# Writing out the attention loop of a two-stage graph layer kernel: 14 iterations as straight code, on one core

## The chip, the cores and the metric

The kernel runs on one core of one Trainium2 chip. The time is device microseconds (us) of one execution, from a median of 3 runs; lower is better. A profile of one execution of the kernel before was taken as well, and all rows below come from it. In the rows the engines are called PE (TensorE, matmuls), PEld (the weight loads of the same engine), DVE (VectorE), ACT (ScalarE), POOL (GpSimd) and SP (SyncE, which here issues the DMAs). An engine's name with a q behind it is its sequencer: the part that reads the instruction stream, computes registers, branches and waits for semaphores. L308 is line 308 of the kernel.

## The reference

There are 32 batches of 256 nodes with 512 features. Each batch is normalised and clipped at zero, goes through two attentions with 8 heads of 64 features (nodes to edges, then edges to nodes, each with a mask from the adjacency matrix), and then through a feed-forward layer.

```python
h = jnp.maximum(_layernorm(x, axis=-1), 0.0)          # x: (32, 256, 512)
...
eq, nk, nv = lin(pe, n2e_q), lin(pe, n2e_k), lin(pe, n2e_v)
edge_features = _attn(eq, nk, nv, n2e_mask)
edge_features = _ln(edge_features + pe, norm1_g, norm1_b)
nq = lin(pe, e2n_q)
ek, ev = lin(edge_features, e2n_k), lin(edge_features, e2n_v)
node_updates = _attn(nq, ek, ev, incidence_matrix)
node_features = _ln(pe + node_updates, norm2_g, norm2_b)
h = jax.nn.gelu(lin(node_features, ffn_w1), approximate=False)
out = _ln(node_features + lin(h, ffn_w2), norm3_g, norm3_b)
...
x = x + out
```

Every product is made of f32 numbers split into a high and a low part, so that one product is three matmuls (or two, for the scores and the weighting of the values).

## The kernel before, in words

The program has two parts, one after the other. `attention_part` does both attentions of all 32 batches and leaves the node features in `node_rows` in memory; `feed_forward_part` reads them in 16 passes of 512 rows.

The unit of the attention part is a half: one attention (`att` 1 or 2) of one batch. A half runs over its 8 heads `u`. For each head TensorE makes the scores (`scores`, L623 and L624), transposes the probabilities of the head before (L632) and weighs the values of the head before that (L648, L649); after each second head it transposes the finished heads (L659). Between these it does the projections of a later half, its `side`, in 8 groups `j` that are spread over the heads: two groups of transposes (L590), four groups for queries and keys and two for values (L562 to L564). ACT makes the exponentials (L767) and the high parts, DVE the masked maxima (L899), the low parts (L867, L880, L887, L906) and the row statistics, POOL the masks and the residual sums, SP the DMAs. A half with `ahead` also loads and normalises the input of a batch to come, which gives DVE the extra work of `x_moments`.

Each engine has its own program, written by the same function `schedule`, which calls `do_setup`, `do_half`, `do_project` and `do_drain` in one order for all engines. The engines meet only through semaphores that count up over the whole run and are never reset; a wait is for a number such as `h.head0 + u + 1`. `schedule` does a few halves as straight code, then a loop of 14 iterations with 4 halves each (`second_half` and `first_half` for `par` 0 and 1), then the last halves as straight code again: first four halves of the very kind that the loop has, of which the last two are without `ahead`, then one more and the last projection and half. Each engine has its own loop counter and its own branch; there is no barrier at the loop's end. In the loop the batch number is an expression of the loop's register, so that the number in a wait and the address of a DMA are computed by register instructions of each sequencer. `at_least` leaves a wait out when its number is a constant that is not positive. In the straight code before and behind the loop the batch is a plain number, and so are the waits and addresses.

The feed-forward part has the same form: `schedule` there (L1129) runs 6 iterations of two passes in a loop with registers. The attention loop's own line is L308.

Of the kernel before, what the change touches and what calls it, by code (L numbers as in the profile page):

```python
# [13 lines left out]
B, N, D, H = 32, 256, 512, 8  # L14
# [137 lines left out]
def first_half(k, par, before=True, side=True, ahead=True):  # L152

    return Half(1, k, par, 2 * k - 1,
                before=Half(2, k - 2, par, 2 * k - 2) if before else None,
                side=Side(2, k - 1, 1 - par) if side else None, ahead=ahead)


def second_half(k, par, side=True, ahead=True):

    return Half(2, k, par, 2 * k + 2,
                before=Half(1, k + 1, 1 - par, 2 * k + 1),
                side=Side(1, k + 2, par) if side else None, ahead=ahead)
# [9 lines left out]
def attention_part(nc, x, adj, adj_t, w, columns, bv1_row, bv2_row, peeled_rows, node_rows, feed):  # L173


    with ExitStack() as ctx:
# [124 lines left out]
        def schedule(do_setup, do_project, do_half, do_drain, loop):  # L301

            do_setup()
            start = Half(1, 0, 0, 0, side=Side(1, 1, 1), ahead=False)
            do_half(start)
            do_half(Half(1, 1, 1, 1, before=start, ahead=False))
            do_project(Side(2, 0, 0))
            with loop(0, (B - 4) // 2) as i:  # L308
                for par in (0, 1):
                    do_half(second_half(2 * i + par, par))  # L310
                    do_half(first_half(2 * i + par + 2, par))
            do_half(second_half(B - 4, 0))
            do_half(first_half(B - 2, 0))
            do_half(second_half(B - 3, 1, ahead=False))
            do_half(first_half(B - 1, 1, ahead=False))
            end = second_half(B - 2, 0, side=False, ahead=False)
            do_half(end)
            do_project(Side(2, B - 1, 1))
            last = Half(2, B - 1, 1, 2 * B - 1, before=end, ahead=False)
            do_half(last)  # L320
            do_drain(last)
# [4 lines left out]
        def _(sp):  # L326
# [138 lines left out]
            def drain(h):  # L465
                store_node(h)

            schedule(setup, project, half, drain, sp.Fori)

        @block.gpsimd  # L470
        def _(pool):
# [78 lines left out]
            def drain(h):  # L550
                residual(h)
                row_power(h)

            schedule(setup, project, half, drain, pool.Fori)

        @block.tensor
        def _(pe_eng):
# [170 lines left out]
            def drain(h):  # L728
# [4 lines left out]
                transpose_heads(h, PAIRS - 1)  # L733

            schedule(setup, project, half, drain, pe_eng.Fori)

        @block.scalar
# [705 lines left out]
```

How the kernel before makes its waits and increments, by code:

```python
def at_least(engine, semaphore, value):  # L166
    if isinstance(value, int) and value <= 0:
        return
    engine.wait_ge(semaphore, value)
# [167 lines left out]
            def store_pe(batch, par):  # L338
                sp.wait_ge(s_pe, batch + 1)
                hold(sp, s_passed["sp"])
                sp.dma_start(peeled_rows[bass.ds(batch * N, N), :].rearrange(
                    "(t p) d -> p t d", p=P), pe[par][:, :, :]).then_inc(s_pe_stored, 16)
# [1 line left out]
            def store_node(half):  # L344
                sp.wait_ge(s_ln, half.pos + 1)
                hold(sp, s_passed["sp"])
                for t in range(NT):
                    sp.dma_start(node_rows[bass.ds(half.batch * N + t * P, P), :].rearrange(
                        "p (c n) -> p c n", c=PAIRS), rows[half.slot][:, :, t * P:(t + 1) * P]).then_inc(s_node, 16)
                sp.wait_ge(s_node, (half.batch + 1) * 16 * NT)
                hold(sp, s_passed["sp"])
# [1 line left out]
            def cross_queries(side):  # L353
                sp.wait_ge(s_hi, side.first + 5)
                hold(sp, s_passed["sp"])
                for a in range(2):
                    own, other = slice(a * HD, (a + 1) * HD), slice((1 - a) * HD, (2 - a) * HD)
                    sp.dma_start(q_cross[side.slot][other, a::2, :].bitcast(F32),
                                 q_hi[side.slot][own, a::2, :].bitcast(F32)).then_inc(s_q_crossed, 16)
# [137 lines left out]
            def residual(h):  # L498
                pool.wait_ge(s_rows, (h.pos + 1) * PAIRS)
                pool.wait_ge(s_inv, h.pos + 1)
```

## Time and profile before

| | us |
|---|---|
| time, median of 3 runs | 3678.41 (3674.8 to 3679.8) |
| the profiled execution, span from its first to its last instruction | 3680.4 |
| TensorE busy in the span (matmuls) | 3480.0 (95%) |
| DVE busy | 2471.8 (67%) |
| ACT busy | 1805.2 (49%) |

The span is that of the one profiled execution, and no other time is known of that execution; the runs were taken apart from it. TensorE is busy nearly all the time, DVE two thirds of it over the whole span. The attention part takes about the first 2200 us, the feed-forward part the rest.

### The profile page before, as it was taken

The page shows a single profiled execution, that of the slowest core. Times are in us where ns is not written, and L with a number is a line of the kernel's source. Part 1 is how long each engine was busy: PE and PEld are TensorE (multiplying, and loading weights), DVE is VectorE, ACT ScalarE, POOL GpSimd, SP SyncE. Part 2 cuts the span into 40 slices and gives each one's busy share as a digit, 9 for nine tenths or more (in the row PEclk, how much of TensorE's full clock was granted, in tenths as well). Part 3 has the DMA queues.
Part 4 walks back from the last instruction along what each step waited for, and adds up shares of the span by engine and source line. Part 5 has one row for each costly group of instructions (what it writes and reads, how often), then busy time and mean ns, then how long its engine had stood idle before and what let it go on. Part 6 is the DMA issues. An engine that isn't in the chain of part 4 may idle for free. (4 is left out here: it accounts for less than half of the span.)

```text
span 3680.4 us, 66870 instructions
## 1 busy us (share of the span) xinstructions
PE 3480.0 (95%) x21800; PEld 3124.5 (85%) x21800; DVE 2471.8 (67%) x5757; ACT 1805.2 (49%) x4510; POOL 1128.9 (31%) x893
## 2 busy tenths in 40 slices
PE   7899999999999999999999967999999999999998
PEld 6789989899888998989989956888888888888886
DVE  6788888888888888888888862444444444444443
ACT  5677777777777777777777751111111111111110
POOL 1233323333223332333323222333333333333334
PEclk8999999999999999999999978999999999999999
DMA  3122121221222212112122131000000000000000
GB/s 118 44 61 60 48 64 56 58 63 50 62 56 58 62 46 67 56 53 68 50 62 56 51 110 66 35 35 35 34 34 34 34 34 34 34 34 34 34 35 23
DMA packets 147470, 188.50 MB, mean 51 GB/s; under 512 B 9024, under 2 KB 90944, under 8 KB 147136
## 3 DMA queue, kind: packets, MB, share of 16 engines
q1 hardware_dynamic: 147136, 184.34, 16.3%
q8 instruction: 173, 2.83, 0.3%
q14 instruction: 161, 1.32, 0.1%
HBM read 100.43 MB, written 50.33 MB: 41 GB/s over the span
## 5 line engine op out<-in xcount | busy, mean ns | idle before, releaser
L562 PE MATMUL proj_ps<-matrices 128*128 128x256 f32 (+1 forms) x2560 | 824.3, 322 | 57.5 <-DVE k_both L880 42.5
L564 PE MATMUL proj_ps<-matrices 128*128 128x256 f32 (+1 forms) x2560 | 782.7, 306 | 0.0
L563 PE MATMUL proj_ps<-matrices 128*128 128x256 f32 (+1 forms) x2560 | 782.5, 306 | 0.0
L1309 ACT ACTIVATE hid<-hid_ps,b_c 128x512 f32<-128x512 f32 x256 | 176.6, 690 | 1175.4 <-PE hid_ps L1245 1175.4
L1341 DVE CAST hid_hi<-hid 128x512 fp32r<-128x512 f32 x256 | 155.3, 607 | 795.3 <-ACT hid L1309 795.3
L562 PEld LDWEIGHTS proj_ps<-matrices 128*128 128x128 f32 x2560 | 489.3, 191 | 84.8 <-issue 36.3
L564 PEld LDWEIGHTS proj_ps<-matrices 128*128 128x128 f32 x2560 | 489.7, 191 | 21.9
L563 PEld LDWEIGHTS proj_ps<-matrices 128*128 128x128 f32 x2560 | 491.1, 192 | 11.5
L767 ACT ACTIVATE probs<-scores_ps,neg_max 128x256 f32<-128x256 f32 x1024 | 475.7, 473 | 24.4 <-DVE neg_max L899 13.0
L776 ACT ACTIVATE probs_t_hi<-probs_t_ps 128x512 fp32r<-128x512 f32 x512 | 304.7, 595 | 349.7 <-PE probs_t_ps L632 349.7
L899 DVE CUSTOM_DVE_ANT_0 scores_ps<-scores_ps,mask 128x256 f32<-128x256 f32 x1024 | 413.8, 445 | 63.9 <-PE scores_ps L624 59.2
L906 DVE TENSOR_TENSOR probs_t_lo<-probs_t_ps,probs_t_hi 128x512 fp32r<-128x512 f32 x512 | 353.9, 691 | 137.0 <-ACT probs_t_hi L776 129.2
L1243 PE MATMUL hid_ps<-z_t_hi,matrices 128*128 128x512 f32 x1024 | 401.2, 392 | 4.1 <-DVE z_t_lo L1323 2.5
L1257 PE MATMUL out_ps<-matrices,hid_hi 128*128 128x512 f32 x1024 | 401.1, 392 | 0.1
L1245 PE MATMUL hid_ps<-z_t_hi,matrices 128*128 128x512 f32 x1024 | 399.6, 390 | 0.0
L1244 PE MATMUL hid_ps<-z_t_lo,matrices 128*128 128x512 f32 x1024 | 399.5, 390 | 0.0
L1259 PE MATMUL out_ps<-matrices,hid_lo 128*128 128x512 f32 x1024 | 398.5, 389 | 0.0
L1258 PE MATMUL out_ps<-matrices,hid_hi 128*128 128x512 f32 x1024 | 398.5, 389 | 0.0
L623 PE MATMUL scores_ps<-k_both,q_cross 128*128 128x256 f32 x1024 | 286.7, 301 | 43.8 <-issue 43.8
L632 PE MATMUL probs_t_ps<-ident,probs 128*128 128x128 f32 x2048 | 311.0, 275 | 0.0
L510 POOL TENSOR_TENSOR rows<-rows,inv_sums 128x512 f32<-128x512 f32 x128 | 132.8, 1058 | 538.5 <-DVE rows L916 538.5
L478 POOL TENSOR_SCALAR mask<-adj_raw 128x512 bf16<-128x512 f32 x64 | 123.9, 1936 | 550.0 <-DVE neg_max L899 487.4
(103 smaller groups left out, 7283.2 us busy)
## 6 DMA issues: line engine op xcount, KB each, us to landing
q_cross<-q_hi SPq DMA_DIRECT2D x128, 256.0 KB, 3.9
pe<-x SPq DMA_DIRECT2D x32, 512.0 KB, 4.1
pe_rows<-pe SPq DMA_DIRECT2D x32, 512.0 KB, 3.2
pe_again<-pe_rows SPq DMA_DIRECT2D x32, 512.0 KB, 3.9
node_rows<-rows SPq DMA_DIRECT2D x64, 256.0 KB, 2.7
z<-node_rows SPq DMA_DIRECT2D x16, 1024.0 KB, 5.7
xr<-x SPq DMA_DIRECT2D x16, 1024.0 KB, 7.7
out<-xr SPq DMA_DIRECT2D x64, 256.0 KB, 2.0
```

The source lines that it names most:

```text
L562: mm(out, stat_hi, mov_hi, start=first, stop=False)
L563: mm(out, stat_hi, mov_lo, start=False, stop=False)
L564: return mm(out, stat_lo, mov_hi, start=False, stop=last)
L767: last = act.activation(probs[:, t, :], scores_ps[u % 2][:, t * N:(t + 1) * N], ACT.Exp, bias=neg_max[:, u % 2, t:t + 1], scale=-1.0, accu ...
L899: last = dve.tensor_tensor_reduce(s, s, mask[h.slot][:, t, :], -SCALE, 3e38, ALU.add, ALU.min, neg_max[:, u % 2, t:t + 1])
L906: dve.tensor_tensor(probs_t_lo[:, :, :].rearrange("p t n -> p (t n)"), probs_t_ps[u % 2][:, :], probs_t_hi[:, :, :].rearrange("p t n -> p ...
L1243: mm(o, feed.w1(0, d, f), z_t_hi[:, d, :], start=d == 0, stop=False)
L1244: mm(o, feed.w1(0, d, f), z_t_lo[:, d, :], start=False, stop=False)
L1245: last = mm(o, feed.w1(1, d, f), z_t_hi[:, d, :], start=False, stop=d == DC - 1)
L1257: mm(o, hid_hi[f % 2][:, s], feed.w2(0, f), start=f == 0, stop=False)
L1258: mm(o, hid_hi[f % 2][:, s], feed.w2(1, f), start=False, stop=False)
L1259: last = mm(o, hid_lo[f % 2][:, s], feed.w2(0, f), start=False, stop=f == FT - 1)
```

## The change

The register loop of the attention part becomes a Python loop, so that all 14 iterations are written out for each of the five engines. The loop variable is now a plain number: waits are for constants, DMA addresses are constants, and the register instructions and branches of L308 are no longer in the program. The halves, their order on every engine, the tiles and the DMAs are the same. The loop of the feed-forward part stays.

```diff
             do_half(start)
             do_half(Half(1, 1, 1, 1, before=start, ahead=False))
             do_project(Side(2, 0, 0))
-            with loop(0, (B - 4) // 2) as i:
+            for i in range((B - 4) // 2):
                 for par in (0, 1):
                     do_half(second_half(2 * i + par, par))
                     do_half(first_half(2 * i + par + 2, par))
```

The first place is TensorE's order at the end of an iteration. Before, the last matmuls of the fourth half are followed by the loop's register instruction and branch, and what follows in the program are the halves behind the loop:

```order
L648 MATMUL heads_ps<-probs_t_hi,v 128x256
L649 MATMUL heads_ps<-probs_t_lo,v 128x256
L648 MATMUL heads_ps<-probs_t_hi,v 128x256
L649 MATMUL heads_ps<-probs_t_lo,v 128x256
L629 REGISTER_ALU
L632 MATMUL probs_t_ps<-ident,probs 128x128 x4
L308 REGISTER_ALU
L308 COMPARE_AND_BRANCH
L623 MATMUL scores_ps<-k_both,q_cross 128x256
L624 MATMUL scores_ps<-k_both,q_hi 128x256
```

Now, at the end of the first of the 14 written-out iterations, the same matmuls are followed by the scores of the next iteration's first half:

```order
L648 MATMUL heads_ps<-probs_t_hi,v 128x256
L649 MATMUL heads_ps<-probs_t_lo,v 128x256
L648 MATMUL heads_ps<-probs_t_hi,v 128x256
L649 MATMUL heads_ps<-probs_t_lo,v 128x256
L632 MATMUL probs_t_ps<-ident,probs 128x128 x4
L623 MATMUL scores_ps<-k_both,q_cross 128x256
L624 MATMUL scores_ps<-k_both,q_hi 128x256
L623 MATMUL scores_ps<-k_both,q_cross 128x256
L624 MATMUL scores_ps<-k_both,q_hi 128x256
L590 MATMUL proj_ps<-ident,pe 128x128 x8
```

So on TensorE nothing moved but the register instructions and the branch, which are gone.

The second place is DVE in the first half of the loop, from the row statistics of head 4 to the low part of the keys of head 5 (`k_both`, the second group of keys), which TensorE's next projection group waits for. Before:

```order
L930 REGISTER_ALU
L932 BN_AGGR row_mv<-row_stats 128x2
L933 REGISTER_ALU
L934 TENSOR_SCALAR row_var<-row_mv 128x2
L895 REGISTER_ALU
L899 ISA scores_ps,neg_max<-scores_ps,mask 128x256
L899 ISA neg_max 128x1
L899 ISA scores_ps,neg_max<-scores_ps,mask 128x256
L899 ISA neg_max 128x1
L863 REGISTER_ALU
L880 SCALAR_TENSOR_TENSOR k_both<-proj_ps,n2e_k_b_col,k_both 64x256 x4
```

Now:

```order
L932 BN_AGGR row_mv<-row_stats 128x2 x2
L934 TENSOR_SCALAR row_var<-row_mv 128x2
L899 ISA scores_ps,neg_max<-scores_ps,mask 128x256
L899 ISA neg_max 128x1
L899 ISA scores_ps,neg_max<-scores_ps,mask 128x256
L899 ISA neg_max 128x1
L880 SCALAR_TENSOR_TENSOR k_both<-proj_ps,n2e_k_b_col,k_both 64x256 x4
```

Four register instructions are gone between the same DVE operations, in the same order.

## Rows read from the trace of the kernel before

**Rows 1.** The page: busy time, then TensorE in 40 slices of the span.

```profile
PE 3480.0 (95%) x21800; PEld 3124.5 (85%) x21800; DVE 2471.8 (67%) x5757; ACT 1805.2 (49%) x4510; POOL 1128.9 (31%) x893
...
PE   7899999999999999999999967999999999999998
```

**Rows 2.** Windows: the loop's 14 iterations, then the four written-out halves behind it.

```profile
core 0: us, PE busy (x) PEld busy (x) DVE busy (x) ACT busy (x) POOL busy (x), PEclk, DMA share, GB/s
140.98:1982.08 1841.10, 1759.21 (x13441) 1678.05 (x13440) 1581.74 (x4196) 1356.25 (x3636) 560.21 (x475) 0.99 0.20 57
1982.08:2109.34 127.26, 124.67 (x963) 118.88 (x962) 111.15 (x295) 95.20 (x259) 39.42 (x33) 1.00 0.17 49
```

**Rows 3.** TensorE's waits inside the loop: total us, times, longest.

```profile
PE proj_ps L562 <- DVE k_both L880: 39.9, 56, 0.7
PE scores_ps L623 <- issue: 39.0, 13, 3.4
PE proj_ps L590 <- DVE matrices L887: 0.6, 1, 0.6
```

**Rows 4.** All instructions of L308, the loop's branches: ns minimum/median/maximum, first and last start.

```profile
L308 PEldq COMPARE_BRANCH  x14: 83/3422/3940, 268.4 to 1981.3; - x14
...
L308 ACTq COMPARE_BRANCH  x14: 40/45/45, 269.8 to 1982.7; - x14
...
L308 DVEq COMPARE_BRANCH  x14: 60/68/68, 270.3 to 1983.2; - x14
```

**Rows 5.** Timeline around one of the 13 loop ends: start us, us, engine, line.

```profile
1457.38 0.22 ACT L767 ACTIVATION_READ_ACCUMULATOR probs<-scores_ps,neg_max 128x1 f32 x1
...
1459.19 0.38 PE L623 MATMUL scores_ps<-k_both,q_cross 128*128 128x256 f32 x1 [3.26 <-issue]
...
1460.11 0.43 DVE L899 CUSTOM_DVE_ANT_0 scores_ps<-scores_ps,mask 128x256 f32<-128x256 f32 x1 [2.69 <-PE scores_ps L624]
```

**Rows 6.** Timeline at the loop's exit, where the branch is not taken.

```profile
1981.73 0.60 PE L632 MATMUL probs_t_ps<-ident,probs 128*128 128x128 f32 x4
...
1982.08 0.36 PE L623 MATMUL scores_ps<-k_both,q_cross 128*128 128x256 f32 x1
```

**Rows 7.** Windows: the half behind three loop ends; two halves behind the loop.

```profile
272.70:306.00 33.30, 32.59 (x240) 31.35 (x241) 25.85 (x67) 21.78 (x59) 7.75 (x7) 0.95 0.21 58
...
1722.10:1753.85 31.75, 31.01 (x240) 29.77 (x241) 25.64 (x69) 21.69 (x59) 7.76 (x7) 1.00 0.23 62
1853.00:1886.30 33.30, 32.59 (x241) 31.37 (x241) 25.88 (x69) 21.82 (x59) 7.77 (x7) 0.95 0.21 58
1982.08:2013.85 31.77, 31.18 (x243) 29.73 (x242) 27.47 (x73) 23.50 (x65) 9.66 (x8) 1.00 0.26 76
2013.85:2045.83 31.98, 31.18 (x243) 29.72 (x242) 28.96 (x79) 24.83 (x67) 10.40 (x9) 1.00 0.15 43
```

**Rows 8.** Two windows of 3.35 us, just behind one loop end and next.

```profile
1327.75:1331.10 3.35, 3.35 (x18) 3.35 (x17) 2.02 (x6) 1.20 (x2) 0.00 (x0) 0.50 0.42 116
1331.20:1334.55 3.35, 3.35 (x31) 3.35 (x30) 2.07 (x6) 2.37 (x7) 0.00 (x0) 1.00 0.35 119
```

**Rows 9.** TensorE's waits in the first two halves behind the loop.

```profile
PE proj_ps L562 <- DVE k_both L880: 1.3, 2, 0.7
```

**Rows 10.** Instruction fetches by DMA, packets, MB and share: in the loop's window.

```profile
q8 instruction: 138, 2.26, 0.5%
```

**Rows 11.** The same in the window of the four written-out halves.

```profile
q8 instruction: 8, 0.13, 0.4%
```

**Rows 12.** All DMA queues in 2678 to 3430 us, inside the feed-forward loop.

```profile
q1 hardware_dynamic: 13632, 26.22, 9.3%
```

**Rows 13.** TensorE's branch of the feed-forward loop, and one iteration's window.

```profile
L1129 PEldq COMPARE_BRANCH  x6: 76/212/243, 2589.7 to 3482.3; - x6
...
2589.70:2768.20 178.50, 178.23 (x803) 147.31 (x801) 78.10 (x115) 27.65 (x40) 59.59 (x42) 1.00 0.10 35
```

## The prediction

> **What bounds the kernel now.** I read the page first, then the loop as a window, TensorE's waits inside it, the branches of the loop's line, and last the written-out halves behind the loop. The page shows TensorE busy for 95% of the span and in all slices of the attention part but the ends [rows 1], so only what TensorE loses can come back. The loop's 14 iterations take 1841.1 us, 131.5 each. The four halves behind it have the same matmuls in the same order, but plain numbers and no branch, and take 127.3 [rows 2]. So the trace of before already holds a sample of the code that the change writes 14 times.
>
> What the loop loses is seen in TensorE's waits [rows 3]: 39.9 us in 56 waits, one for each half, on DVE's low part of the keys, and 39.0 us in 13 waits marked "issue", which means that nothing in the profile was waited for. There are 13 taken branches in 14 iterations. TensorE's sequencer needs 3.4 us (median) for a taken branch and 0.083 us for the last one, which is not taken; ACT's and DVE's branch records are 45 to 68 ns [rows 4]. At one loop end ACT has had no work since 1457.6 us, TensorE starts at 1459.19 after 3.26 us of nothing, and DVE's first maxima wait 2.69 us for TensorE [rows 5]: everybody stands behind this branch. At the exit the same scores start inside TensorE's running sequence, with no gap [rows 6]. So the gap is the taken branch and not data that come late.
>
> The gap has a second cost. Of the 13 halves behind a taken branch, 8 take 33.3 us and 5 take 31.7; three are shown. The slower ones have TensorE busy for 32.6 instead of 31.0 us, with a mean granted clock of 0.95 instead of 1.00 [rows 7]. Looked at closely, the clock stands at 0.50 (1.2 GHz) for some 3.4 us just behind the gap, with 18 matmuls in 3.35 us, and then at 1.00 (2.4 GHz) with 31 in as long [rows 8]. TensorE had done nothing before it fell. Behind the exit, with no gap, the clock is 1.00 in each half shown [rows 7].
>
> **The change, part by part.**
>
> *The branch.* 13 taken branches go: 39.0 us of idle TensorE [rows 3]. ACT, DVE, POOL and SP lose their branches too; at 45 to 68 ns each they lie beside TensorE's work and I cost them at nothing. If one of them had its own stall, it would lie under TensorE's 3.3 us now, and show only when that is gone; the exit [rows 6] says nothing of a taken branch on them, but written-out code has none.
>
> *The clock.* With no gap it should not fall: 8 times 1.6 us (32.6 less 31.0) is 12.8 us. Bounds: 0 if the fall has another cause, 12.8 if all of it is the gap's. I take 12.8, since the falls stand behind gaps.
>
> *Register instructions.* Four of them go between two DVE operations in the stretch shown above. DVE's low part of the keys is what TensorE waits for, 0.71 us a half in the loop (39.9 over 56), and 1.3 us in two halves behind the loop (one `second_half`, one `first_half` with `ahead`, as in the loop) [rows 9]. So 28 pairs would wait 36.4 us instead of 39.9: 3.5 us back. Bounds: 0 (the two halves are chance) and 39.9 (the wait ends altogether). I take 3.5, because the nearest row is that of the very code. TensorE's and ACT's register instructions lie under work that is queued.
>
> *Sum.* 39.0 + 12.8 + 3.5 = 55.3 us. A second way checks it: the two halves behind the loop take 31.77 and 31.98 us [rows 7], so an iteration of two such pairs takes 127.5, and 14 take 1785.0. The wait of 0.6 us behind the first projection [rows 3] stays: 1785.6 instead of 1841.1, which is 55.5 less. I use two pairs and not the window of four halves (127.3), since its last two lack the moments of `ahead` on DVE.
>
> *What is late next.* DVE is busy for 1581.7 us in the loop [rows 2], 113.0 an iteration; against 127.5 that is 89%, so it loses its slack at the loop's end but not its place behind TensorE. The row that bears on a build-up is the half of 31.98 us [rows 7]: with the one before it, it follows the last three halves of the loop without a branch between, and the wait has not grown [rows 9].
>
> *The profiled execution and the median.* Its span is 3680.4 us, 2.0 over the median of 3678.41. 3680.4 less 55.5 is 3624.9, and less 2.0 gives **3622.9 us**, 1.5% under before. A measurement of this kernel can tell about 0.2% (7.4 us) from no change.
>
> **The rivals.**
>
> *The clock falls anyway (4%).* For it: one cannot see in rows what the clock reacts to, and 5 of 13 gaps had no fall. Against: full clock in the halves without a gap [rows 7]. Then 55.5 less 12.8 is gained: 3635.7 us.
>
> *The gap is not the branch's (2%).* If TensorE's sequencer only seemed to branch while the first scores' data were late, the wait would stay at the same 13 places, and only 3.5 us come back: 3674.9, no change that can be measured. Against it stand the exit without a gap [rows 6] and the 0.083 us of the branch not taken [rows 4]. The Trainium skill ("Advanced Engine Details and Errata", section "Control Flow Timing") gives a compare-and-branch as about 108 ns; by that page 14 of them are an estimated 1.5 us, and the kernel would come to 3676.9. The trace disagrees with it for TensorE's taken branch in this loop (3422 ns) and is nearer to it for the other engines (45 to 68 ns).
>
> *DVE's wait ends altogether (3%).* The catch-up in fewer register instructions grows over an iteration, and the 36.4 us go as well: 3586.5 us. Against: behind the loop the wait is still 1.3 us in two halves [rows 9].
>
> *The feed-forward loop starts to stall (3%).* Its branch takes 0.212 us when taken, and no instruction is fetched there in 750 us [rows 12, 13], while the attention loop fetches 138 blocks [rows 10]. So the body of the feed-forward loop, some 800 matmuls and as many weight loads, stays where it is fetched to, and that of the attention loop, 960 and 960 [rows 2], does not. The change moves the feed-forward code to other places; if it then fits no longer, its 5 taken branches cost 3.0 us each (39.0 over 13) and the clock 8/13 of 1.6, together 20 us: 3642.9. The Trainium skill ("Runtime: NRT & Kernel Launch", section "Instruction fetch mechanics") gives TensorE room for 2048 instructions in blocks of 256. By that page the attention loop's 1920 leave an estimated 128 for waits, registers and unaligned ends, and the other's 1600 an estimated 448, which speaks against this rival; the trace agrees so far that the one is fetched anew and the other is not, and no row shows the place of a block.
>
> *Slower: straight code starves (3%).* TensorE now reads 14 times as much program, once. The mechanism would be a stall where a fetched block ends and the next one is not there, at TensorE's sequencer. For it: a branch to code that was not there costs 3.4 us [rows 4]. Against: the four halves behind the loop cross 8 blocks [rows 11], and in the first two TensorE waits for DVE alone [rows 9]. Written out, the loop has 14 times 8, so 112 blocks, fewer than the 138 fetched now [rows 10]. At 3.0 us a stall the gain is used up at the 19th (55.5 over 3.0), and from there the kernel is slower; with a quarter of the blocks, 28, it is 28 times (3.0 + 1.0 for the clock) or 112 us, less 55.5: 3735 us.
>
> **How the numbers follow.** The forecast as summed has 85%, its own range 3618 to 3629: the third term may double or be nothing, 3.5 us either way, and the runs of before lie within 3.6 us under their median and 1.4 over it. To it come 4, 2, 3, 3 and 3%. The range 3617 to 3636 holds the first case and the one with the clock, 8 in 10 at the least. Faster by over 0.2%: 85 + 4 + 3 + 3 = 95%; within: 2%; slower: 3%.
>
> **What would show it.** No branch of L308 on any engine; no wait "issue" before the scores of L623 from 141 us on; 14 stretches of four halves with 127.5 us each; granted clock 1.00 in every half from the first written-out iteration to the drain; TensorE's busy time at 3467 us (3480.0 less 12.8); TensorE's wait for the keys still at 56 places with 0.6 to 0.7 us; instruction blocks on the first queue down by about 26 in the attention part (138 to 112); the feed-forward part unchanged. The prediction is wrong if "issue" waits stand at other places, if DVE's wait grows from half to half, or if the feed-forward branches take 3 us.

## The result and the profile after

The kernel with the attention loop written out takes 3618.87 us (median of 4 runs, 3617.67 to 3619.58), against 3678.2 us for the kernel before, 59.3 less. The ratio is 0.9836, with a 95% interval of 0.9822 to 0.9850. The profiled execution has a span of 3617.7 us, 62.7 less than before.

The page after: busy time, TensorE and its granted clock in 40 slices, and the instruction queues.

```profile
PE 3459.9 (96%) x21800; PEld 3105.6 (86%) x21800; DVE 2465.0 (68%) x5757; ACT 1799.7 (50%) x4510; POOL 1128.1 (31%) x893
...
PE   6899999999999999999999849999999999999997
...
PEclk8999999999999999999999979999999999999999
...
q8 instruction: 145, 2.38, 0.3%
q14 instruction: 108, 0.88, 0.1%
```

The windows of the same 14 iterations and of the first two halves of the second iteration, which answer to [rows 2, 7]:

```profile
141.27:1920.99 1779.72, 1745.72 (x13442) 1664.47 (x13440) 1574.53 (x4196) 1350.76 (x3636) 559.97 (x475) 1.00 0.20 58
268.79:300.57 31.78, 31.19 (x243) 29.73 (x242) 27.30 (x73) 23.43 (x65) 9.68 (x8) 1.00 0.27 76
300.57:332.34 31.77, 31.18 (x244) 29.73 (x242) 28.96 (x79) 24.85 (x67) 10.39 (x9) 1.00 0.14 42
```

TensorE's waits in the 14 iterations (us in total, times, longest), which answer to [rows 3]:

```profile
PE proj_ps L562 <- DVE k_both L880: 30.6, 56, 0.6
PE proj_ps L590 <- DVE matrices L887: 0.6, 1, 0.6
```

The stretch went from 1841.1 to 1779.7 us, 61.4 of the span's 62.7. Its three parts can be read off: the 39.0 us of "issue" waits are gone, TensorE's busy time fell from 1759.2 to 1745.7 (13.5 us, the clock), and the wait for DVE's keys fell from 39.9 to 30.6 (9.3 us). Together that is 61.8. The forecast took as its sample two halves behind the loop, 31.77 and 31.98 us; two halves of the same kinds in the stretch now take 31.78 and 31.77. There is no instruction left on L308, and the feed-forward loop's branch on TensorE is as it was:

```profile
L1129 PEldq COMPARE_BRANCH  x6: 76/208/229, 2527.3 to 3419.6; - x6
```

### The profile page after: what moved, and what is told of

Same layout as the page of the kernel before. It is cut to its first block and busy times, and to the rows that moved or that the text cites. A ratio compares the mean times of both kernels' runs of the same rounds, so it can differ in the third digit from the quotient of the medians.

```text
span 3617.7 us, 61881 instructions
## 1 busy us (share of the span) xinstructions
PE 3459.9 (96%) x21800; PEld 3105.6 (86%) x21800; DVE 2465.0 (68%) x5757; ACT 1799.7 (50%) x4510; POOL 1128.1 (31%) x893
## 5 line engine op out<-in xcount | busy, mean ns | idle before, releaser
L1198 POOL TENSOR_TENSOR rstd<-var,neg_half 128x4 f32<-128x4 f32 x16 | 16.3, 1017 | 854.7 <-DVE var L1357 854.7
```

## The experiments

In each kernel of the first seven experiments a single engine, or a few, has the loop or the written-out code. `schedule` gets the loop from each engine's program, so that can be chosen for one engine alone. Times are compared with the kernel before, run again on the same chip (3681 to 3683 us there). An edit that adds lines shifts the line numbers; the names of the tiles stay.

```diff
+            def iteration(i):
+                for par in (0, 1):
+                    do_half(second_half(2 * i + par, par))
+                    do_half(first_half(2 * i + par + 2, par))
+
+            if loop is None:
+                for i in range((B - 4) // 2):
+                    iteration(i)
+            else:
+                with loop(0, (B - 4) // 2) as i:
+                    iteration(i)
...
-            schedule(setup, project, half, drain, pe_eng.Fori)
+            schedule(setup, project, half, drain, None)
```

**TensorE alone written out** (the edit as shown).

> Only TensorE's 14 iterations are written out; DVE, ACT, POOL and SP keep the register loop. Theory (the gain is TensorE's taken branch with its fetch, and the clock that falls behind the gap; DVE's register instructions set a third, small term): 39.0 us of branches and 12.8 us of clock come back, DVE's wait stays at about 39.9 us in 56 places, so 3678.2 less 51.8 is 3626 us. Rival (the other engines' taken branches stall as well and were hidden under TensorE's): TensorE now waits for them at 13 places for 1 to 3 us, which gives 3640 to 3665 us. Rival (the gain comes from constant waits on all engines): under 20 us, 3660 or more.

Measured: 3683.42 us, ratio 1.0004 (0.9995 to 1.0013). Nothing came back, so the first theory fell. The first rival had the 13 waits right; they came at its upper end, 3.0 us each, and with them no gain at all, where it had 3640 to 3665 us. TensorE's waits from 141 to 1960 us:

```profile
PE proj_ps L569 <- DVE k_both L887: 39.6, 55, 0.7
PE proj_ps L569 <- DVE matrices L874: 39.3, 13, 3.1
```

The 13 waits marked "issue" are now 13 waits for DVE, with the same sum. The timeline around one of them shows who is late, and the branch records of the loop's line show how short the profile has these branches:

```profile
1457.14 0.22 ACT L774 ACTIVATION_READ_ACCUMULATOR probs<-scores_ps,neg_max 128x1 f32 x1
...
1458.83 0.28 PE L631 MATMUL scores_ps<-k_both,q_hi 128*128 128x256 f32 x1
1459.35 1.09 ACT L751 ACTIVATE matrices<-proj_ps 128x512 fp32r<-128x512 f32 x2 [1.99 <-issue]
...
1460.54 0.43 DVE L906 CUSTOM_DVE_ANT_0 scores_ps<-scores_ps,mask 128x256 f32<-128x256 f32 x1 [3.36 <-issue]
...
1462.10 0.36 PE L569 MATMUL proj_ps<-matrices 128*128 128x256 f32 x1 [2.99 <-DVE matrices L874]
```

```profile
L317 ACTq COMPARE_BRANCH  x14: 40/45/45, 265.6 to 1985.0; - x14
...
L317 DVEq COMPARE_BRANCH  x14: 60/68/68, 266.1 to 1985.5; - x14
```

DVE stood for 3.36 us and ACT for 1.99 us with nothing that the profile says they waited for, just behind branches whose records last 0.07 and 0.05 us. On these two engines the record of a branch ends before its cost begins. In the kernel before the same stalls lay under TensorE's, at the same moment. Its trace shows them in the register instruction that opens the loop's body (FUSED_REGOPS on the loop's line), which waits for no semaphore. These are the loop's records at the loop end of [rows 5]:

```profile
L308 ACTq COMPARE_BRANCH  x1: 45/45/45, 1456.3 to 1456.3; - x1
...
L308 DVEq COMPARE_BRANCH  x1: 68/68/68, 1456.8 to 1456.8; - x1
L308 PEldq FUSED_REGOPS  x1: 59/59/59, 1458.8 to 1458.8; - x1
L308 ACTq FUSED_REGOPS  x1: 68/68/68, 1459.6 to 1459.6; - x1
L308 DVEq FUSED_REGOPS  x1: 74/74/74, 1459.6 to 1459.6; - x1
```

ACT goes on 3.2 us and DVE 2.8 us after its branch, both later than TensorE. Over the 13 loop ends it is 3.1 to 3.3 us on ACT and 2.8 to 3.6 on DVE, but 0.2 to 0.3 on POOL and SP. DVE's wait behind the loop's end was put down to TensorE's scores [rows 5], though DVE could have started at most half a microsecond earlier. In the run with TensorE alone written out the granted clock fell behind the gap as well, at 10 of the 13 places, and TensorE has no branch there.

**DVE alone, ACT alone written out** (`None` for that engine).

> Only DVE's iterations are written out. Theory (DVE's register instructions make its low part of the keys late): TensorE's wait for it falls from 39.9 to about 31 us, the 13 branch gaps and the clock falls stay, so about 9 us less, 3669 us. Rival (the wait's length comes from ACT or from the gaps themselves): no change, 3678 us, wait still 39 us or more.

> Only ACT's iterations are written out. Theory (the wait is set by DVE's register instructions): nothing, 3678 us, TensorE's wait for the keys still 39 us or more. Rival (ACT's register instructions delay the high part, which DVE needs first): 5 to 9 us less, 3669 to 3673 us, and the wait falls to about 31 us.

Measured: DVE 3676.91 us, ratio 0.9986 (0.9977 to 0.9995); ACT 3675.97 us, ratio 0.9987 (0.9978 to 0.9996). The branch gaps stayed in both (41.3 and 38.5 us in 13 waits). TensorE's wait for the keys, of DVE's kernel first and of ACT's second:

```profile
PE proj_ps L569 <- DVE k_both L887: 35.1, 55, 0.7
```

```profile
PE proj_ps L569 <- DVE k_both L887: 35.2, 55, 0.6
```

One of the 56 waits lies behind the window, so it is the single wait that compares: 0.71 us before (39.9 over 56), 0.64 in both kernels, 4 us over 56 waits. Both of my theories named DVE alone; the loop's form costs this wait something on both engines, half on each.

**All but TensorE written out.**

> DVE, ACT, POOL and SP written out, TensorE alone keeps the loop. Theory: the 13 taken branches on TensorE stay at 3.4 us each, with 39 us of idle time marked issue and 8 or so clock falls; only DVE's wait shrinks by about 9 us, 3669 us. Rival (constant waits and addresses on the other engines are the gain, or the gap waits for them): 30 us or more come back, 3648 us or less.

Measured: 3673.93 us, ratio 0.9972 (0.9958 to 0.9985): 7.5 us less, where the theory had about 9. The waits:

```profile
PE scores_ps L630 <- issue: 39.5, 13, 3.4
PE proj_ps L569 <- DVE k_both L887: 30.2, 55, 0.6
```

The wait for the keys is 0.55 us each, down by the two halves together, and the 13 gaps are there in full. TensorE's own branch holds the core alone as well as DVE's and ACT's did.

**Three written out; ACT alone with the loop; DVE alone with the loop.** In the second and third all other engines are written out.

> TensorE, DVE and ACT written out; SP and POOL keep the register loop and its branches. New theory, after the run with TensorE alone: TensorE, DVE and ACT each stall some 3 us after their own taken branch, at the same moment, so that the gap goes only when all three are written out. It expects the whole gain here: no gap, clock 1.00, 62 us less than before. Rival (SP's or POOL's branch holds the core next): gaps of 1 to 3 us at 13 places stay, 20 to 50 us less gain.

> ACT alone keeps the loop, all others are written out. New theory: ACT's first instruction after its branch comes 3.1 us late, the projections' high parts are late for DVE, and TensorE waits about 2 us at 13 places for them (26 us) with some clock falls behind it (up to 13 us): 25 to 40 us over the written-out kernel. Rival (the records of ACT's branch, 45 ns, are its whole cost): within 3 us of the written-out kernel.

> DVE alone keeps the loop, all others are written out. New theory: DVE's first instruction after its branch comes 3.5 us late, later than ACT's, so TensorE waits about 3 us at 13 places (39 us), with clock falls (about 13 us) and DVE's own register instructions (about 5 us): 50 to 57 us over the written-out kernel, nearly all of the gain lost. Rival (the records of DVE's branch, 68 ns, are its whole cost): only the 5 us of register instructions are lost.

Measured: three written out 3619.25 us, ratio 0.9830 (0.9814 to 0.9847), the whole gain, while SP and POOL still branch back 13 times, with no stall behind it (0.2 to 0.3 us to the next register instruction). ACT alone with the loop 3648.1 us, ratio 0.9909 (0.9892 to 0.9926), so 29 us over that. DVE alone with the loop 3676.13 us, ratio 0.9985 (0.9975 to 0.9995), 57 us over it. TensorE's waits, with ACT's loop first and with DVE's loop second:

```profile
PE proj_ps L569 <- DVE k_both L887: 35.4, 56, 0.7
PE proj_ps L569 <- DVE matrices L874: 20.5, 13, 1.6
```

```profile
PE proj_ps L569 <- DVE matrices L874: 37.2, 13, 3.0
PE proj_ps L569 <- DVE k_both L887: 35.0, 55, 0.6
```

With ACT's loop the 13 gaps are 1.6 us long and the clock stays at 1.00 in the whole stretch; 20.5 us of gaps and 4.5 of the longer wait for the keys nearly make up the 29; the rest lies in TensorE's busy time in the stretch (1748.2 against 1745.1 us). With DVE's loop the gaps are 2.9 us, the clock fell behind 9 of the 13, and nearly all of the gain is lost, as the new theory had it.

**Seven iterations of eight halves** on all engines.

```diff
-            with loop(0, (B - 4) // 2) as i:
-                for par in (0, 1):
-                    do_half(second_half(2 * i + par, par))
-                    do_half(first_half(2 * i + par + 2, par))
+            with loop(0, (B - 4) // 4) as k:
+                for i in (2 * k, 2 * k + 1):
+                    for par in (0, 1):
+                        do_half(second_half(2 * i + par, par))
+                        do_half(first_half(2 * i + par + 2, par))
```

> All engines keep a loop, of 7 iterations with 8 halves each, so 6 taken branches instead of 13. Theory: each taken branch costs the gap (3.0 us) and the clock behind it (about 1.0 us on the mean), the register instructions stay: 7 times 4.0 is 28 us less than before. Rival (the gain comes from constants in waits and addresses): no change. Rival (a longer body makes each refetch longer): less than 20 us.

Measured: 3658.54 us, ratio 0.9934 (0.9917 to 0.9951), 24 us less where 28 were expected. The waits and the branch:

```profile
PE proj_ps L563 <- DVE k_both L881: 40.0, 56, 0.7
PE scores_ps L624 <- issue: 18.2, 6, 3.3
```

```profile
L308 PEldq COMPARE_BRANCH  x7: 76/3378/3840, 395.4 to 1958.5; - x7
```

Half of the branches, half of the gap (20.8 us less), at the same price each: a body twice as long costs no more at its end. The clock gave back almost nothing, where 7 us were reckoned: it fell behind all 6 gaps, not behind 8 in 13, and some falls lasted longer, so that TensorE's busy time in the stretch is 1757.4 us against 1759.2 before:

```profile
140.20:1959.26 1819.06, 1757.44 (x13441) 1676.33 (x13440) 1581.90 (x4196) 1355.29 (x3636) 560.11 (x475) 0.99 0.21 57
```

The wait for the keys is still 40.0 us with half of the branches. So the 9 us of this wait over the written-out kernel's 30.6 do not come from the branches but from what else the loop's form brings to every half; what the edit takes away besides the branches are the register instructions.

**A gap without a branch**, in the written-out kernel. The copies write a tile that nothing reads. `gap` is called behind iterations 0 to 12; TensorE's is shown first, then ACT's.

```diff
+            def gap(i):
+                pe_eng.wait_ge(s_gap, 8 * (i + 1))
...
+            def gap(i):
+                act.wait_ge(s_probs_t, 8 * (4 * i + 6) - 1)
+                for n in range(8):
+                    if i or n:
+                        act.wait_ge(s_gap, 8 * i + n)
+                    act.activation(spare[:, :], ident[:, :], ACT.Copy).then_inc(s_gap, 1)
```

> The written-out kernel with a gap and no branch: behind each of the first 13 iterations ACT makes eight small copies, one after the other, and TensorE waits for the last. Theory (the clock falls because TensorE stands idle): with gaps of some 3 us, half or more of the 13 places show a granted clock of 0.50 behind the gap, and the kernel is 13 times the gap and some 10 us of clock slower than the written-out one, about 3668 us. Rival (the branch or its fetch lowers the clock): clock 1.00 at all 13 places, about 3658 us.

Measured: 3695.32 us, ratio 1.0036 (1.0022 to 1.0050). The gaps came out at 4.2 us instead of 3, 55.1 us in 13 waits, which is 16 of the 27 us of the miss. The windows just behind the first and the last of them show the clock, as it does at all 13:

```profile
272.95:276.30 3.35, 3.35 (x18) 3.35 (x16) 2.10 (x6) 1.19 (x2) 0.00 (x0) 0.50 0.48 182
1870.30:1873.65 3.35, 3.35 (x19) 3.35 (x17) 2.11 (x6) 1.20 (x2) 0.00 (x0) 0.50 0.48 177
```

The profiled span is 76.9 us over that of the written-out kernel; less the 55.1 of gaps, 21.8 remain for 13 falls, 1.7 each. So the clock falls behind an idle TensorE without any branch; without these gaps the same written-out code keeps 1.00 in the whole stretch.

**A body that fits.** TensorE alone keeps the loop, and inside it two of the three matmuls of every projection product are left out (only high by high is made).

```diff
+                if looping[0]:
+                    return mm(out, stat_hi, mov_hi, start=first, stop=last)
                 mm(out, stat_hi, mov_hi, start=first, stop=False)
                 mm(out, stat_hi, mov_lo, start=False, stop=False)
                 return mm(out, stat_lo, mov_hi, start=False, stop=last)
```

> TensorE alone keeps the loop, and inside the loop two of the three matmuls of each projection product are left out, so that the body has 640 matmuls and 640 weight loads instead of 960 and 960. The time is not comparable. Theory (TensorE's branch stalls because its code has been overwritten and is fetched anew): the branch record falls from 3.4 us to 0.2 us, as in the feed-forward loop, no wait marked issue stands behind it, and the first queue fetches next to nothing between the second and the last iteration. Rival (the branch stalls by its place in the program, or by the waits behind it): 3 us and more stay.

Measured: 3572.69 us in a single run, not comparable. The loop's branch on TensorE, the first queue between 300 and 1800 us, and then the branch of the feed-forward loop, whose code was not touched:

```profile
L320 PEldq COMPARE_BRANCH  x14: 76/208/234, 265.9 to 1869.7; - x14
```

```profile
q8 instruction: 1, 0.02, 0.0%
```

```profile
L1142 PEldq COMPARE_BRANCH  x6: 83/3550/3768, 2478.4 to 3372.8; - x6
```

In the same window the kernel with TensorE alone in the full loop fetched 113 packets there and branched in 3.5 us. With the shorter body it is one packet and 0.21 us, and no wait is marked issue: the branch stalls because its code has to be fetched anew. From one branch to the next TensorE's trace has 2116 records in the full loop, about 1480 in the shortened one and 1688 in the feed-forward loop. And by chance the run made the feed-forward loop do what one of my rivals feared: at another place in the program the same code is fetched anew at each loop end, with 3.55 us a branch. From 2500 to 3300 us the first queue has 39 packets there, against 1 in the kernel after.

**The feed-forward loop made too long**, attention written out.

```diff
-            with loop(1, PASSES // 2 - 1) as i:
-                do_pass(2 * i, 0, i)
-                do_pass(2 * i + 1, 1, i)
+            with loop(0, (PASSES // 2 - 2) // 2) as k:
+                for i in (2 * k + 1, 2 * k + 2):
+                    do_pass(2 * i, 0, i)
+                    do_pass(2 * i + 1, 1, i)
```

> Attention written out; the feed-forward loop has 3 iterations of 4 passes instead of 6 of 2. Theory (a body that is too long is fetched anew): its 2 taken branches cost 3 us and more on TensorE with a clock fall of up to 1.6 us each, where 5 taken branches cost 0.2 us hidden: 6 to 9 us over the written-out kernel, 3625 to 3628 us. Rival (the feed-forward branch is cheap for another reason, such as the work queued around it): 3619 us.

Measured: 3619.48 us, ratio 0.9831 (0.9815 to 0.9848): the rival's number. The branch is slow, as the theory had it, and yet costs next to nothing. Its records, and the timeline of TensorE around one of the two:

```profile
L1129 PEldq COMPARE_BRANCH  x3: 76/3474/3863, 2704.5 to 3419.8; - x3
```

```profile
2704.19 1.03 PE L1232 MATMUL t_ps<-ident,z 128*128 128x128 f32 x8
2704.98 0.48 PE L1258 MATMUL out_ps<-matrices,hid_hi 128*128 128x512 f32 x1
...
2707.57 0.39 PE L1260 MATMUL out_ps<-matrices,hid_lo 128*128 128x512 f32 x1
2708.79 0.49 PE L1244 MATMUL hid_ps<-z_t_hi,matrices 128*128 128x512 f32 x1 [0.83 <-issue]
```

The sequencer reaches the branch at 2704.5 us with 3.4 us of matmuls already handed to the array, which run until 2708.0. Of 3.9 us of branch 0.83 are left as a gap. In the attention loop little was queued: at the loop end of [rows 5] the sequencer reached its branch at 1454.9 us, and the last matmul ended at 1455.9.

**Both loops written out**: attention as in the change, and `for i in range(1, PASSES // 2 - 1)` in place of the feed-forward loop.

> Attention and feed-forward loop both written out. Theory: a branch whose code is still there costs TensorE 0.2 us under queued matmuls, so nothing is to be gained: within 1.5 us of the written-out attention alone, 3618 to 3620 us. Rival (register waits in the feed-forward loop cost as they do in the attention loop): 2 to 6 us less.

Measured: 3617.09 us (3615.95 to 3617.91), ratio 0.9824 (0.9807 to 0.9840). That is 1.8 us under the change's own median, more than the 1.5 that the theory allows and less than the rival's 2. The two intervals overlap, and the runs were made at different times, with the kernel before at 3682.2 us beside this one and at 3678.2 beside the change: that there is anything to gain is not shown.

## Why the prediction was right, and where its steps were off

The time lay in the range, 4.0 us under the forecast of 3622.9, and the sign and the main mechanism held: the taken branches at the loop's ends and the clock behind them made up most of what the loop cost. That it came so near is in part luck. The span was to be 3624.9 us and is 3617.7, 7.2 less. The forecast then took 2.0 off, since the profiled execution of before lies that much over the median; the one of now lies 1.2 under its median, and these 3.2 us hide nearly half of the miss.

*The branch.* The term of 39.0 us came back whole. The reason that I gave was wrong in one step, "ACT, DVE, POOL and SP lose their branches too; at 45 to 68 ns each they lie beside TensorE's work and I cost them at nothing". DVE and ACT stall 3 us as TensorE does, shown by the kernel with TensorE alone written out, which gained nothing. The trace of before had it too, in the same listing as the branch records of [rows 4]: the loop's first register instruction comes about 3 us behind the branch on both. So not everybody stood behind TensorE's branch; three engines stood behind their own. The same passage left room for a stall hidden under TensorE's, and the change takes it away with the others, so the sum was not harmed. A forecast for TensorE alone by the same reasoning would have been 52 us off, and my first expectation was. For SP and POOL the step holds.

*The clock.* 12.8 us were reckoned, 13.5 measured as busy time. That the fall comes with an idle TensorE and not with the branch is shown by the gap made without one.

*Register instructions.* This is the term that was mis-sized: 3.5 us were reckoned and 9.3 came. I took the wait of two halves behind the loop as the sample, 0.65 us on the mean. The first of them had 0.54 and the second 0.74, and the second is the odd one: the next two halves, which I had set aside, have 0.55 each, and so have the halves behind the loop of seven iterations. TensorE's waits in these next two halves of the kernel before:

```profile
PE proj_ps L562 <- DVE k_both L880: 1.1, 2, 0.5
```

What made the one of 0.74 late is not shown. In the 14 written-out iterations the wait is 0.55 (30.6 over 56). Nearly the whole of the miss in the loop, 55.5 predicted against 61.4, is this term. The engines that make it are DVE and ACT, half each (35.1 and 35.2 us in 55 waits with one of them written out), where the forecast named DVE alone and left ACT's register instructions out as lying under queued work.

*The check by the pair of halves* had the same fault, since it was the same sample: 127.5 us an iteration were predicted, 127.1 came. The window of all four halves (127.26 us, [rows 2]) would have given 58.9 us instead of 55.5.

*What is late next.* DVE's wait did not grow from half to half: the 55 halves behind the stretch's first take 31.7 to 31.8 us each. The blocks fetched on the first queue in the stretch are 110, against 112 predicted and 138 before. TensorE's busy time over the whole span was to be 3467 and is 3460; besides the loop, 1.5 us of the difference are the half before it, which the profiled execution of before ran with a mean clock of 0.96 and this one with 1.00, and which is 1.5 us shorter; 4.3 lie in the last half and the drain, where the clock is low for part of the time in every kernel. The half before is chance and not the change: the profile with both loops written out has the fall again. The drain looks like chance too: TensorE is busy there for 23.2 us here and 26.5 before, but also for 26.4 in the kernel with three engines written out.

*The rivals.* Of the starved code nothing was seen. That the feed-forward loop could be fetched anew after a move was real: the change spared it, and the run with the shorter body showed it. Its price was far too high at 20 us: in that run it is five gaps of 0.5 us, 2.6 in all, for the reason that the lengthened feed-forward loop shows. My sentence that the trace is nearer to 108 ns for the other engines read their branch records as if they were the cost. The Trainium skill ("Runtime: NRT & Kernel Launch", section "Instruction fetch mechanics") says that a taken branch to code that is no longer held waits for a fetch before execution goes on; the runs agree for TensorE (3.4 us against 0.2 with a body that fits). For DVE and ACT the kernel before shows both as well: about 3 us from the branch to the next register instruction in the attention loop, and 0.3 us in the shorter feed-forward loop, where nothing is fetched [rows 12]. From the Trainium skill's room of 2048 instructions for TensorE I had estimated 448 to spare for the feed-forward body, which speaks against a refetch after a move; the run with the shorter body disagrees, and by which rule the place decides stays open.

## What to carry to other kernels

A short branch record does not mean a cheap branch: look, on every engine, at when the first register instruction behind it starts, and at the idle time before the first work. Expect stalls of several engines to lie on top of each other, so that taking one away gives nothing until the last is gone. In this kernel a loop whose body is too long to be kept cost about 3 us at each end where the sequencers ran close to the work, and under 1 us where 3.4 us of matmuls were queued ahead of the branch. Written-out code of the same kind elsewhere in the same kernel gives the price of a loop closely; take all of it as the sample, since one half out of two was off here.

## What the runs showed that I had not expected

- On DVE and ACT the stall stands behind the branch record (0.07 and 0.05 us, then 3.36 and 1.99 us of idle engine), on TensorE inside it (3.4 us). SP and POOL, with the shortest bodies (98 and 76 records an iteration, against 410 on ACT and 452 on DVE), have no such stall.
- The same feed-forward code is kept at one place in the program (0.21 us a branch, no fetch) and fetched anew at another (3.55 us).
- The clock fell behind 6 to 11 of the 13 gaps in the six kernels (the one before among them) whose gaps are 2.9 to 3.2 us on the mean, behind 6 of 6 of 3.0 us, behind 13 of 13 of 4.2 us, and behind none of 1.6 us. The length of a gap is not all there is to it: with the shorter body TensorE waits some 440 times for DVE in the stretch, 2.5 us at the longest, and the mean granted clock is 0.92. What decides stays open.

```profile
141.00:1870.00 1729.00, 1338.43 (x8957) 1186.26 (x8956) 1566.58 (x4195) 1357.64 (x3635) 557.90 (x475) 0.92 0.21 59
```
